# Four pairs of places for the loads of the target sums, and one-hots kept in 8 bits

## The chip, the cores and the metric

The kernel runs on one core of a Trainium2 chip. The metric is the device time of one launch in microseconds (us), as the median of several runs. Lower is better.

## The reference

Four graph models run one after the other over the same graph of 3125 nodes and 100,000 edges, each followed by a residual sum and a layer norm. The part that matters here is the same in the last three models: each edge gets a score from its source row and its target row, the scores are turned into a softmax per target, and the weighted source rows are summed by target.

```
# second model (8 heads of 16)
k_j = k[src] + e;  v_j = v[src] + e
logits = sum(q[dst] * k_j, -1) / sqrt(C)
alpha  = ex / denom[dst]                       # softmax over the edges of one target
agg    = segment_sum(alpha[..., None] * v_j, dst, n)
# third model: one weight per edge
out = segment_sum(proj[src, edge_type] * attn_mean[:, None], dst, n)
# fourth model, two layers (4 heads of 32)
out = segment_sum(alpha[:, :, None] * xl[src], dst, n)
```

## The kernel before

The edges are sorted by target once. They lie in G = 52 groups of 16 columns of 128 edges; U = 4 columns are one block, so there are T = 4 blocks in a group and 208 blocks in all. Every block's edges have targets in few tiles of 128 nodes, so a one-hot matrix (edge by position in the target's tile, 128 x 4 x 128) moves rows between edges and nodes as a product on TensorE.

Each of the last three models (the fourth has two layers, so four times in all) runs two long loops:

- `scores(...)`, with the tags l1s (second model), l2s, l31s and l32s. GpSimd gathers the source rows of a block (L999, four indirect DMAs per block). VectorE builds the block's one-hot in 16 bits in one of two buffers `OH16[b]` (L986); TensorE turns it (L1102), ScalarE copies the turned one to `OHT` (L1157), TensorE multiplies it with the node table (L1108), and VectorE forms the scores. SyncE stores the rows to `scr_spill` (L1216). Only in the second model ScalarE also loads edge attributes (L1160) and copies them after TensorE turned them (L1117, L1165), TensorE multiplies them (L1123), and SyncE stores the 16-bit one-hots to `scr_hot` (L1203). There VectorE waits, before it overwrites `OH16[b]`, until the store that reads it has landed (`s_hot`).
- `aggregate(...)`, with the tags l1g, l2g, l31g and l32g, which sums over the target's edges. A step takes block k of two neighbouring groups (e = 0, 1); there are T = 4 steps in a turn, and M = 26 turns, so 104 steps. SyncE loads for each step the rows (256 KB per group, L1468) and the one-hots (128 KB per group, L1470): four DMAs. VectorE multiplies the rows by the weights (L1372, in l2g L1376, two per step), ScalarE copies the weights beside them (L1456) and widens the one-hots to 32 bits (L1458, two per step), TensorE multiplies (L1443, eight products, 16 instructions), and VectorE adds the four results out of PSUM into `SUMS` (L1392, four per step). VectorE does step k+1's multiplications before it adds step k's results. At the start of each turn VectorE loads the turn's tile numbers into registers.

The places for the loads are two pairs: `slot(k, e) = (2k + e) % 4`. SyncE loads step k+2 once step k's rows and one-hots have been read:

```
def turn_of(m, last):
    for k in range(T):
        sp.wait_ge(s_v.sem, ready(m, k, 1))
        sp.wait_ge(s_oh.sem, m * (2 * T) + (2 * k + 2))
        load(m + k // 2, (k + 2) % T)
```

The order on every engine is written out by hand; semaphores hold the engines together.

Of the kernel before, what the change touches and what calls it, by code (L numbers as in the profile page):

```python
# [11 lines left out]
P = 128  # L12
# [9 lines left out]
U = 4  # L22
# [79 lines left out]
def gnn_kernel(nc, A, out):  # L102
    ctx = ExitStack()
    with ctx:
# [43 lines left out]
        d_msg = nc_dram("tab_msg", [NPAD * TYPES, 2 * D])  # L148
        d_spill = nc_dram("spill", [G, P, C, D])
        d_attr = nc_dram("attr", [G, P, C, ED])  # L150
        d_hot = nc_dram("hot", [G, P, C, P], BF16)


        X = sb("x", [P, NT, D])
# [32 lines left out]
        def over(buf, at, shape, dt=F32, parts=P):  # L187

            n = 1
            for s in shape:  # L190
                n *= s
            if dt in (BF16, U16):
                v = buf[0:parts, at:at + (n + 1) // 2].bitcast(dt)[:, 0:n]
            else:
                v = buf[0:parts, at:at + n]
                if dt != F32:
                    v = v.bitcast(dt)
            if len(shape) == 1:
                return v
            names = "abcd"[:len(shape)]  # L200
            sizes = {m: s for m, s in zip(names[1:], shape[1:])}
            return v.rearrange(f"p ({' '.join(names)}) -> p {' '.join(names)}", **sizes)
# [767 lines left out]
        IDX = over(XT, T * U * (2 * D + ED), [T, U], U32)  # L970
        OH = over(FW, 0, [2, U, P])
        OH16 = over(FW, 0, [2, U, P], BF16)
        OHT = over(FW, 1024, [2, U, P])
        ATT = over(FW, 2048, [2, U, P], F32, ED)
        SUM = over(FW, 3072, [2, U, D])
# [33 lines left out]
        def scores(tag, kind, table, width, qw):  # L1009
# [12 lines left out]
            landed = 16 * U  # L1022
            s_attr = [sem(f"{tag}_attr{k}") for k in range(T)]
            s_hot, s_gate3 = [sem(f"{tag}_hot{b}") for b in range(2)], sem(tag + "_gate3")
            ops = {"mha": 3, "rules": 6, "gatv2": 4}[kind]

            def turned(b):
# [7 lines left out]
            with sem.block() as block:  # L1035
# [11 lines left out]
                def _(dve):  # L1047
# [7 lines left out]
                    with dve.Fori(0, G) as i:  # L1055
                        t = Step(s_v, i, T * ops)
                        for k in range(T):
                            b = k % 2
                            dve.wait_ge(s_ohT.sem, i * T + k + 1)
                            if mha:  # L1060
                                dve.wait_ge(s_hot[b].sem, i * (T // 2 * 16) + (k // 2 * 16 + 16))
                            one_hot(dve, OH16[:, b, :, :], dl, i * C + (k + 2) * U).then_inc(s_oh.sem, 1)
                            dve.wait_ge(s_land[k].sem, i * landed + (s_land[k].n + landed))
                            dve.wait_ge(s_q.sem, i * T + k + 1)
# [89 lines left out]
                @block.scalar  # L1154
                def _(act):
                    def copy_one_hots(b):
                        act.activation(OHT[:, b, :, :], turned(b), ACT.Copy).then_inc(s_ohc.sem, 1)  # L1157

                    def load_attrs(i, k):
                        act.dma_start(RING2[:, k, :, :], d_attr[bass.ds(i, 1), :, k * U:(k + 1) * U, :]  # L1160
                                      .rearrange("g p c d -> (g p) c d")).then_inc(s_attr[k].sem, 16)

                    def copy_attrs(b, n):
                        act.wait_ge(s_at.sem, n)
                        act.activation(ATT[:, b, :, :].rearrange("p a d -> p (a d)"), PS[0:ED, 6 + b, :], ACT.Copy)\  # L1165
                           .then_inc(s_atc.sem, 1)

                    def turn_of(i, left):
                        for k in range(T):
                            b, g, n = k % 2, (k + 1) // T, (k + 1) % T  # L1170
                            if mha and g < left:
                                copy_attrs(1 - b, i * T + k + 2)
                                if g + 1 < left:
                                    load_attrs(i + g + 1, n)
                            act.wait_ge(s_ohT.sem, i * T + k + 3)
                            act.wait_ge(s_q.sem, i * T + k + 1)
                            copy_one_hots(b)

                    if mha:
                        for k in range(T):  # L1180
                            load_attrs(0, k)
                    for b in range(2):
                        act.wait_ge(s_ohT.sem, b + 1)
                        copy_one_hots(b)
                    if mha:
                        copy_attrs(0, 1)
                        load_attrs(1, 0)
                    with act.Fori(0, G - 2) as i:
                        turn_of(i, 3)
                    turn_of(G - 2, 2)  # L1190
                    turn_of(G - 1, 1)

                @block.sync
                def _(sp):
# [3 lines left out]

                    def keep_one_hots(i, k):
                        b = k % 2  # L1200
                        sp.wait_ge(s_oh.sem, i * T + (k + 1))
                        sp.sem_inc(s_gate3.sem, 1)
                        sp.dma_start(d_hot[bass.ds(i, 1), :, k * U:(k + 1) * U, :].rearrange("g p c d -> (g p) c d"),  # L1203
                                     OH16[:, b, :, :]).then_inc(s_hot[b].sem, 16)

                    def turn_of(i, last):
                        for k in range(T):
# [120 lines left out]
                    act.activation(XS, XS, ACT.Exp, scale=-scale if own else scale).then_inc(s_a.sem, 1)  # L1328


        VIN = over(XT, 0, [T, U, D])
        MSG = over(XT, 2048, [T, U, D + HD])
        OH4, OH8 = over(FW, 0, [T, U, P]), over(TT, NT * (D + HD), [T, U, P])
        OHB = over(TT, NT * (D + HD) + T * U * P, [T, U, P], BF16)

        SUMS = over(TT, 0, [NT, D + HD]), over(FW, T * U * P, [NT, D + HD])

        def aggregate(tag, heads, add, eps=0.0):
# [2 lines left out]

            sem = Phase()
            s_v, s_sum = sem(tag + "_v"), sem(tag + "_sum")
            s_land = [sem(f"{tag}_land{n}") for n in range(T)]
            s_end, s_own = sem(tag + "_end"), sem(tag + "_own")
            W = D + (HD if heads else 0)
            loops = heads and not add
            landed = 32
            s_oh, s_gate = sem(tag + "_oh"), sem(tag + "_gate")
            s_hot = [sem(f"{tag}_hot{n}") for n in range(T)]  # L1350
# [12 lines left out]
            with sem.block() as block:  # L1363
                @block.vector
                def _(dve):
                    def build(t, m, k):
                        for e in range(2):
                            n, g = slot(k, e), m * 2 + e
                            dve.wait_ge(s_land[n].sem, m * landed + (16 * (k // 2) + 16))
                            if heads:  # L1370
                                la = head(LA[:, bass.ds(g, 1), k * U:(k + 1) * U, 0:heads])
                                t.inc(dve.tensor_tensor(MSG[:, n, :, 0:D].rearrange("p a (h c) -> p a h c", h=heads),  # L1372
                                                        VIN[:, n, :, :].rearrange("p a (h c) -> p a h c", h=heads),
                                                        bc(la, 3, D // heads), ALU.mult))
                            else:
                                t.inc(dve.tensor_tensor(MSG[:, n, :, 0:D], VIN[:, n, :, :],  # L1376
                                                        bc(ALPHA[:, bass.ds(g * C + k * U, U)], 2, D), ALU.mult))

                    def turn_of(m, last):
# [68 lines left out]
                def _(act):  # L1448

                    with act.Fori(0, M) as m:  # L1450
                        for k in range(T):
                            act.wait_ge(s_sum.sem, m * T + (k - 1 + T))
                            for e in range(2):
                                n, nth = slot(k, e), 2 * k + e
                                if heads:
                                    act.activation(MSG[:, n, :, D:W], head(LA[:, bass.ds(m * 2 + e, 1), k * U:(k + 1) * U, :]), ACT.Copy)  # L1456
                                act.wait_ge(s_hot[n].sem, m * landed + (16 * (k // 2) + 16))
                                act.activation(hot(nth), OHB[:, n, :, :], ACT.Copy).then_inc(s_oh.sem, 1)  # L1458
# [5 lines left out]
                @block.sync  # L1464
                def _(sp):
                    def load(m, k):
                        for e in range(2):
                            sp.dma_start(VIN[:, slot(k, e), :, :], d_spill[bass.ds(m * 2 + e, 1), :, k * U:(k + 1) * U, :]  # L1468
                                         .rearrange("g p c d -> (g p) c d")).then_inc(s_land[slot(k, e)].sem, 16)
                            sp.dma_start(OHB[:, slot(k, e), :, :], d_hot[bass.ds(m * 2 + e, 1), :, k * U:(k + 1) * U, :]  # L1470
                                         .rearrange("g p c d -> (g p) c d")).then_inc(s_hot[slot(k, e)].sem, 16)

                    def turn_of(m, last):
                        for k in range(T):
                            if last and k >= 2:
                                continue
                            sp.wait_ge(s_v.sem, ready(m, k, 1))
                            sp.sem_inc(s_gate.sem, 1)
                            sp.wait_ge(s_oh.sem, m * (2 * T) + (2 * k + 2))
                            sp.sem_inc(s_gate.sem, 1)  # L1480
                            load(m + k // 2, (k + 2) % T)

                    for k in range(2):
                        load(0, k)
                    with sp.Fori(0, M - 1) as m:
                        turn_of(m, False)
                    turn_of(M - 1, True)


        QT0 = QT[:, 0:NT * (D + 1)].rearrange("p (t q) -> p t q", q=D + 1)  # L1490
# [748 lines left out]
```

## Time and profile before

| | |
|---|---|
| median of 3 runs | 9996.98 us (9988.94 to 10003.8) |
| the profiled execution's own time | 9972.85 us |
| its span | 9971.1 us |
| VectorE busy | 6783.1 us, 68% |
| TensorE busy (matmul) | 5012.1 us, 50% |
| GpSimd busy | 5008.1 us, 50% |
| ScalarE busy | 2745.2 us, 28% |
| DMA moved | 1163.93 MB, mean 117 GB/s |

The span is one execution on the chip, from first to last instruction. No engine is busy throughout: the program is a chain of stages with different limits, so the shares above say little about one stage. Most rows below are therefore cut to one stage by a window of time. "Idle before" is the time for which an engine stood still, and the releaser is what ended it.

### The profile page before, as it was taken

To read this page: it belongs to the slowest core of one execution; us is meant where nothing else is said; L and a number is where in the kernel's file an instruction comes from. 1 tells how busy PE (TensorE), PEld (TensorE's weight loads), DVE (VectorE), ACT (ScalarE), POOL (GpSimd) and SP (SyncE) were. 2 spreads that over 40 slices of the span, in tenths; PEclk is the share of its full clock that TensorE was granted. 3 is DMA by queue.
4 is the path that set the end of the run, shared out by engine and by line. 5 is a ranking of instruction groups with operands and counts; after the bars stand their busy time and mean duration, and the time that the engine had idled before them with its cause. 6 is when DMAs were issued, how large, how long until landed. Compare 5 with 4: busy or idle time off the path is not lost. (4 is left out here: it accounts for less than half of the span.)

```text
span 9971.1 us, 134288 instructions
## 1 busy us (share of the span) xinstructions
PE 5012.1 (50%) x26043; PEld 4108.4 (41%) x26044; DVE 6783.1 (68%) x15119; ACT 2745.2 (28%) x6155; POOL 5008.1 (50%) x5134
## 2 busy tenths in 40 slices
PE   0110145555657888464655554354444364444455
PEld 0110124444626667364234444353444354444444
DVE  9969946666745666675236666777777777777767
ACT  5412225555721222242111111231111142111133
POOL 0037767777766777200027776005777502777700
PEclk9555556666656676698885666795555597555578
DMA  0002222222246777382985555362344274444446
GB/s 13 0 17 50 50 52 51 51 51 51 51 43 196 206 204 205 92 249 67 253 232 154 156 155 138 120 209 76 99 100 100 70 232 132 100 103 101 103 146 193
DMA packets 1108547, 1163.93 MB, mean 117 GB/s; under 512 B 134742, under 2 KB 865663, under 8 KB 1108467
## 3 DMA queue, kind: packets, MB, share of 16 engines
q1 hardware_dynamic: 787779, 670.12, 22.3%
q0 software_dynamic: 187936, 413.32, 18.7%
q10 hardware_dynamic: 132752, 79.71, 2.7%
q14 instruction: 64, 0.52, 0.0%
q8 instruction: 16, 0.26, 0.0%
HBM read 775.30 MB, written 387.30 MB: 117 GB/s over the span
## 5 line engine op out<-in xcount | busy, mean ns | idle before, releaser
L1108 PE MATMUL psum<-sb_qt,sb_fw 128*128 x6688 | 1713.3, 431 | 1782.4 <-DVE sb_xt L994 1757.9
L999 POOL DMA_INDIRECT sb_xt<-scr_tab_xl,sb_xt x1664 | 1658.9, 997 | 1618.8 <-DVE sb_xt L994 1136.1
L1108 PEld LDWEIGHTS psum<-sb_qt,sb_fw 128*128 128x128 f32 x6688 | 1458.4, 306 | 2015.7 <-issue 2015.7
L1157 ACT ACTIVATE sb_fw<-psum 128x512 f32<-128x512 bf16 x840 | 501.4, 597 | 3748.2 <-PE psum L1102 3748.2
L999 POOL DMA_INDIRECT sb_xt<-scr_tab_dst,sb_xt x880 | 844.4, 960 | 284.4 <-issue 261.1
L999 POOL DMA_INDIRECT sb_xt<-scr_tab_kv,sb_xt x832 | 811.2, 975 | 285.3 <-issue 228.2
L999 POOL DMA_INDIRECT sb_xt<-scr_tab_msg,sb_xt x832 | 802.1, 964 | 299.7 <-issue 225.7
L593 POOL DMA_INDIRECT sb_la<-in_edge_attr,sb_kept x672 | 705.0, 1049 | 284.3 <-issue 219.5
L986 DVE TENSOR_TENSOR sb_fw<-sb_iota,sb_dl 128x512 bf16<-128x512 bf16 x840 | 582.7, 694 | 79.1 <-issue 49.4
L1078 DVE TENSOR_TENSOR sb_fw<-sb_xt,psum 128x512 f32<-128x512 f32 x416 | 285.4, 686 | 458.2 <-DMA sb_xt<-scr_tab_xl,sb_xt 456.0
L485 PE MATMUL psum<-sb_ident,sb_tt 128*128 128x128 f32 x448 | 108.5, 423 | 960.1 <-DVE sb_tt L455 789.9
L1372 DVE TENSOR_TENSOR sb_xt<-sb_xt,sb_la 128x512 f32<-128x512 f32 x624 | 422.9, 691 | 247.3 <-DMA sb_xt<-scr_spill 159.9
L1443 PE MATMUL psum<-sb_xt,sb_fw 128*128 128x136 f32 (+1 forms) x3328 | 451.8, 291 | 271.8 <-DVE sb_xt L1372 103.1
L1696 PE MATMUL psum<-sb_xt,sb_fw 128*128 128x130 f32 x1768 | 359.5, 366 | 455.1 <-ACT sb_fw L1741 455.1
L1443 PEld LDWEIGHTS psum<-sb_xt,sb_fw 128*128 128x128 f32 x3328 | 412.6, 197 | 311.0 <-ACT sb_fw L1458 293.1
L1443 PE MATMUL psum<-sb_xt,sb_tt 128*128 128x136 f32 (+1 forms) x3328 | 446.7, 288 | 180.6 <-DVE sb_tt L1392 93.6
L1102 PE MATMUL psum<-sb_ident,sb_fw 128*128 128x128 bf16 x3360 | 494.6, 297 | 81.3 <-DVE sb_fw L986 81.3
L1696 PEld LDWEIGHTS psum<-sb_xt,sb_fw 128*128 128x128 f32 x1768 | 308.3, 262 | 505.2 <-DVE sb_acc L1643 268.6
L1443 PEld LDWEIGHTS psum<-sb_xt,sb_tt 128*128 128x128 f32 x3328 | 405.4, 194 | 221.2 <-ACT sb_tt L1458 219.2
L485 PEld LDWEIGHTS psum<-sb_ident,sb_tt 128*128 128x128 f32 x448 | 86.9, 222 | 981.3 <-DVE sb_tt L455 794.9
L471 ACT ACTIVATE sb_tt<-sb_tt 128x1024 f32<-128x1024 f32 x278 | 293.8, 1057 | 554.4 <-DVE sb_tt L461 500.8
L1102 PEld LDWEIGHTS psum<-sb_ident,sb_fw 128*128 128x128 bf16 x3360 | 374.3, 139 | 172.1 <-DVE sb_fw L986 86.6
(412 smaller groups left out, 11194.7 us busy)
## 6 DMA issues: line engine op xcount, KB each, us to landing
sb_xt<-scr_spill SPq DMA_DIRECT2D x832, 256.0 KB, 3.7
scr_spill<-sb_xt SPq DMA_DIRECT2D x624, 256.0 KB, 2.4
sb_tt<-scr_hot SPq DMA_DIRECT2D x832, 128.0 KB, 3.6
scr_spill<-sb_tt SPq DMA_DIRECT2D x208, 256.0 KB, 2.7
scr_tab_msg<-sb_fw SPq DMA_DIRECT2D x50, 1024.0 KB, 9.3
scr_tab_msg<-sb_fw ACTq DMA_DIRECT2D x25, 2048.0 KB, 13.3
scr_attr<-sb_la SPq DMA_DIRECT2D x208, 128.0 KB, 1.8
sb_xt<-scr_attr ACTq DMA_DIRECT2D x208, 128.0 KB
```

Of the source, the lines that this page charges most:

```text
L471: s_a.inc(act.activation(words_out(s), words_in(s), ACT.Copy))
L485: m = pe.transpose(psum(b)[:, c * P:(c + 1) * P], t[:, c * P:(c + 1) * P], ident[:, :])
L593: pool.indirect_dma_start(out=ATTRS[:, slot, j, :], out_offset=None, in_=A["edge_attr_64"][:, :], in_offset=bass.IndirectOffsetOnAxis(ap=r ...
L986: return eng.tensor_tensor(to, bc(iota16[:, :], 1, U), bc(labels[:, bass.ds(at, U)], 2, P), ALU.is_equal)
L999: pool.indirect_dma_start(out=ring[:, j, :], out_offset=None, in_=table, in_offset=bass.IndirectOffsetOnAxis(ap=idx[:, j:j + 1], axis=0))\
L1078: t.link(dve, dve.tensor_tensor(SUM[:, b, :, :], x, q[:, :, 0:D], ALU.add))
L1102: m = pe.transpose(turned(b)[:, j, :], OH16[:, b, j, :], ident16[:, :])
L1108: m = pe.matmul(qps(b)[:, j, 0:qw], OHT[:, b, j, :], qt[:, bass.ds(tiles[j], 1), :].rearrange("p a q -> p (a q)"), start=True, stop=True)
L1157: act.activation(OHT[:, b, :, :], turned(b), ACT.Copy).then_inc(s_ohc.sem, 1)
L1372: t.inc(dve.tensor_tensor(MSG[:, n, :, 0:D].rearrange("p a (h c) -> p a h c", h=heads), VIN[:, n, :, :].rearrange("p a (h c) -> p a h c", ...
L1443: ins = pe.matmul(sums(k)[:, j, 0:W], hot(2 * k + e)[:, j, :], MSG[:, slot(k, e), j, 0:W], start=e == 0, stop=e == 1)
L1696: m = pe.matmul(sums[:, j, 0:W0], HOT[:, k, j, :], RA[:, k, j, :], start=True, stop=True)
```

## The change

The one-hots in `scr_hot` become 8-bit numbers. In the scores of the second model ScalarE makes them, from the 16-bit one-hot, right after it has copied the turned one; SyncE stores the 8-bit buffer, and VectorE now waits for ScalarE's copy instead of the store. ScalarE waits for the earlier store from the same 8-bit buffer. In the sums there are four pairs of places, one for each step of a turn: two in the old place and two in `KEPT`, which is free by then. One DMA brings a step's rows of both groups and one its one-hots. SyncE loads step k of the next turn when step k of this one has been read.

```diff
-        d_hot = nc_dram("hot", [G, P, C, P], BF16)
+        d_hot = nc_dram("hot", [G, P, C, P], U8)
...
+        OHB = over(FW, 512, [2, U, P], U8)
...
                             if mha:
-                                dve.wait_ge(s_hot[b].sem, i * (T // 2 * 16) + (k // 2 * 16 + 16))
+                                dve.wait_ge(s_byte.sem, i * T + k + 1)
...
+                    def bytes_of(b):
+                        act.activation(OHB[:, b, :, :], OH16[:, b, :, :], ACT.Copy).then_inc(s_byte.sem, 1)
...
                             copy_one_hots(b)
+                            if mha and (left > 1 or k < T - 2):
+                                act.wait_ge(s_hot[b].sem, i * (T // 2 * 16) + (k // 2 * 16 + 16))
+                                bytes_of(b)
...
-                        sp.wait_ge(s_oh.sem, i * T + (k + 1))
+                        sp.wait_ge(s_byte.sem, i * T + (k + 1))
...
-                                     OH16[:, b, :, :]).then_inc(s_hot[b].sem, 16)
+                                     OHB[:, b, :, :]).then_inc(s_hot[b].sem, 16)
...
-        VIN = over(XT, 0, [T, U, D])
+        VINS = over(XT, 0, [T, U, D]), over(KEPT, 0, [T, U, D])
...
-        OHB = over(TT, NT * (D + HD) + T * U * P, [T, U, P], BF16)
+        OHBS = over(TT, NT * (D + HD) + T * U * P, [T, U, P], U8), over(KEPT, T * U * D, [T, U, P], U8)
...
+            places = lambda arrays, k: arrays[k // 2][:, 2 * (k % 2):2 * (k % 2) + 2, :, :]
...
                     def load(m, k):
-                        for e in range(2):
-                            sp.dma_start(VIN[:, slot(k, e), :, :], d_spill[bass.ds(m * 2 + e, 1), :, k * U:(k + 1) * U, :]
-                                         .rearrange("g p c d -> (g p) c d")).then_inc(s_land[slot(k, e)].sem, 16)
-                            sp.dma_start(OHB[:, slot(k, e), :, :], d_hot[bass.ds(m * 2 + e, 1), :, k * U:(k + 1) * U, :]
-                                         .rearrange("g p c d -> (g p) c d")).then_inc(s_hot[slot(k, e)].sem, 16)
...
+                        pair = lambda table: table[bass.ds(m * 2, 2), :, k * U:(k + 1) * U, :].rearrange("g p c d -> p g c d")
+                        sp.dma_start(places(VINS, k), pair(d_spill)).then_inc(s_land[k].sem, 16)
+                        sp.dma_start(places(OHBS, k), pair(d_hot)).then_inc(s_hot[k].sem, 16)
+
+                    for k in range(T):
+                        load(0, k)
+                    with sp.Fori(0, M - 1) as m:
                         for k in range(T):
...
                             sp.wait_ge(s_v.sem, ready(m, k, 1))
                             sp.sem_inc(s_gate.sem, 1)
                             sp.wait_ge(s_oh.sem, m * (2 * T) + (2 * k + 2))
                             sp.sem_inc(s_gate.sem, 1)
-                            load(m + k // 2, (k + 2) % T)
...
+                            load(m + 1, k)
```

SyncE in the loop of the sums, before: one step with its four loads. `sb_xt` holds the rows, `sb_tt` the one-hots.

```order
L1468 ISA
L1468 DMA sb_xt<-scr_spill 128x512
L1470 REGISTER_ALU
L1470 DMA sb_tt<-scr_hot 128x512
L1468 ISA
L1468 DMA sb_xt<-scr_spill 128x512
L1470 REGISTER_ALU
L1470 DMA sb_tt<-scr_hot 128x512
L1477 REGISTER_ALU
```

And now, two steps: the third and fourth pair of places lie in `sb_kept`.

```order
L1483 ISA
L1483 DMA sb_xt<-scr_spill 128x2x512
L1484 DMA sb_tt<-scr_hot 128x2x512
L1490 REGISTER_ALU
L1492 REGISTER_ALU
L1483 ISA
L1483 DMA sb_kept<-scr_spill 128x2x512
L1484 DMA sb_kept<-scr_hot 128x2x512
L1490 REGISTER_ALU
```

Four issues a step have become two, each twice as wide, and a step's places are filled again only for the next turn.

ScalarE in the loop of the second model's scores, before: two blocks.

```order
L1157 ACTIVATE sb_fw<-psum 128x512
L1165 ACTIVATE sb_fw<-psum 64x512
L1160 ISA
L1160 DMA sb_xt<-scr_attr 128x256
L1175 REGISTER_ALU
L1157 ACTIVATE sb_fw<-psum 128x512
L1165 ACTIVATE sb_fw<-psum 64x512
```

And now:

```order
L1161 ACTIVATE sb_fw<-psum 128x512
L1186 ISA
L1164 ACTIVATE sb_fw<-sb_fw 128x512
L1172 ACTIVATE sb_fw<-psum 64x512
L1167 ISA
L1167 DMA sb_xt<-scr_attr 128x256
L1182 REGISTER_ALU
L1161 ACTIVATE sb_fw<-psum 128x512
L1164 ACTIVATE sb_fw<-sb_fw 128x512
L1172 ACTIVATE sb_fw<-psum 64x512
```

The copy into 8 bits (L1164, from and to `sb_fw`) stands between a block's turned one-hot (L1161, before L1157) and the next block's attributes (L1172, before L1165).

## Rows read from the trace of the kernel before

**Rows 1.** Windows: scores l1s, sums l1g, table stores; columns in the first line.

```profile
core 0: us, PE busy (x) PEld busy (x) DVE busy (x) ACT busy (x) POOL busy (x), PEclk, DMA share, GB/s
3100.00:4000.00 900.00, 751.66 (x4226) 622.68 (x4226) 591.73 (x1056) 199.14 (x353) 685.52 (x705) 0.70 0.70 205
4230.00:4550.00 320.00, 219.44 (x1634) 199.42 (x1633) 232.35 (x615) 153.74 (x408) 0.00 (x0) 0.99 0.80 249
4750.00:5080.00 330.00, 219.60 (x473) 93.39 (x473) 74.54 (x136) 56.79 (x108) 6.91 (x24) 0.83 0.95 265
```

**Rows 2.** Line L1392 in l1g, l2g, l31g, l32g: ns min/median/max, first to last start.

```profile
L1392 DVE TENSOR_TENSOR sb_tt<-sb_tt,psum x208: 286/295/298, 4230.4 to 4552.6; 128x136 f32 x104
...
L1392 DVE TENSOR_TENSOR sb_tt<-sb_tt,psum x208: 277/286/290, 6371.5 to 6690.7; 128x128 f32 x104
...
L1392 DVE TENSOR_TENSOR sb_tt<-sb_tt,psum x208: 285/295/298, 8004.8 to 8326.0; 128x136 f32 x104
...
L1392 DVE TENSOR_TENSOR sb_tt<-sb_tt,psum x208: 286/296/298, 9585.9 to 9912.8; 128x136 f32 x104
```

**Rows 3.** Waits, l1g, 4230 to 4550: us in total, times, longest.

```profile
ACT sb_tt L1458 <- DMA sb_tt<-scr_hot: 83.2, 102, 2.1
...
DVE sb_xt L1372 <- DMA sb_xt<-scr_spill: 59.5, 120, 1.5
```

**Rows 4.** Timeline of l1g, SyncE's issues and VectorE: start, us, engine.

```profile
4401.08 0.33 SPq L1468 DMA_DIRECT2D sb_xt<-scr_spill  x1
...
4402.13 0.33 SPq L1468 DMA_DIRECT2D sb_xt<-scr_spill  x1
...
4406.19 1.46 DVE L1372 TENSOR_TENSOR sb_xt<-sb_xt,sb_la 128x512 f32<-128x512 f32 x2 [1.45 <-DMA sb_xt<-scr_spill]
```

**Rows 5.** Line L1468 in l1g.

```profile
DMA to landing us min/median/max: 2.9/3.8/5.1
```

**Rows 6.** Timeline of l1g, VectorE, around the start of a turn.

```profile
4252.23 0.29 DVE L1392 TENSOR_TENSOR sb_tt<-sb_tt,psum 128x136 f32 x1
...
4254.67 1.29 DVE L1372 TENSOR_TENSOR sb_xt<-sb_xt,sb_la 128x512 f32<-128x512 f32 x2 [1.46 <-issue]
4255.89 0.29 DVE L1392 TENSOR_TENSOR sb_tt<-sb_tt,psum 128x136 f32 x1
...
4256.82 0.69 DVE L1372 TENSOR_TENSOR sb_xt<-sb_xt,sb_la 128x512 f32<-128x512 f32 x1
4257.68 0.69 DVE L1372 TENSOR_TENSOR sb_xt<-sb_xt,sb_la 128x512 f32<-128x512 f32 x1 [0.17 <-DMA sb_xt<-scr_spill]
4258.45 0.29 DVE L1392 TENSOR_TENSOR sb_tt<-sb_tt,psum 128x136 f32 x1
```

**Rows 7.** Timeline of l1g, TensorE, the same stretch.

```profile
4256.10 2.12 PE L1443 MATMUL psum<-sb_xt,sb_fw 128*128 128x136 f32 x16 [1.47 <-DVE sb_xt L1372]
```

**Rows 8.** DMA queues: packets, MB, share of 16 engines; l1g, l1s, l31s (7000 to 7800).

```profile
q1 hardware_dynamic: 58328, 79.62, 80.4%
...
q10 hardware_dynamic: 25344, 23.08, 8.5%
...
q1 hardware_dynamic: 80256, 39.86, 18.1%
```

**Rows 9.** Line L1458 in l1g, ns min/median/max.

```profile
L1458 ACT ACTIVATE sb_tt<-sb_tt x104: 614/630/632, 4230.4 to 4549.2; 128x512 f32<-128x512 bf16 x104
```

**Rows 10.** Waits, l1s, 3100 to 4000.

```profile
POOL sb_xt L999 <- issue: 193.2, 634, 0.3
...
DVE sb_fw L986 <- DMA scr_hot<-sb_fw: 10.2, 13, 1.3
```

**Rows 11.** Timeline of one block of l1s.

```profile
3502.42 0.60 ACT L1157 ACTIVATE sb_fw<-psum 128x512 f32<-128x512 bf16 x1 [4.12 <-PE psum L1102]
...
3503.28 0.59 ACT L1165 ACTIVATE sb_fw<-psum 64x512 f32<-64x512 f32 x1 [0.26 <-PE psum L1117]
...
3505.25 2.07 PE L1123 MATMUL psum<-sb_tt,sb_fw 64*128 64x128 f32 x8
```

More of the change, by code:

```diff
@@ L193, in over @@
                 v = buf[0:parts, at:at + (n + 1) // 2].bitcast(dt)[:, 0:n]
+            elif dt == U8:
+                v = buf[0:parts, at:at + (n + 3) // 4].bitcast(dt)[:, 0:n]
             else:
@@ L1024, in scores @@
             s_hot, s_gate3 = [sem(f"{tag}_hot{b}") for b in range(2)], sem(tag + "_gate3")
+            s_byte = sem(tag + "_byte")
             ops = {"mha": 3, "rules": 6, "gatv2": 4}[kind]
@@ L1184, in _ @@
                         copy_one_hots(b)
+                        if mha:
+                            bytes_of(b)
                     if mha:
@@ L1343, in aggregate @@
             s_v, s_sum = sem(tag + "_v"), sem(tag + "_sum")
-            s_land = [sem(f"{tag}_land{n}") for n in range(T)]
+            s_land = [sem(f"{tag}_land{k}") for k in range(T)]
             s_end, s_own = sem(tag + "_end"), sem(tag + "_own")
@@ L1347, in aggregate @@
             loops = heads and not add
-            landed = 32
+            landed = 16
+            places = lambda arrays, k: arrays[k // 2][:, 2 * (k % 2):2 * (k % 2) + 2, :, :]
             s_oh, s_gate = sem(tag + "_oh"), sem(tag + "_gate")
-            s_hot = [sem(f"{tag}_hot{n}") for n in range(T)]
+            s_hot = [sem(f"{tag}_hot{k}") for k in range(T)]
             hot = lambda n: OH4[:, n] if n < T else OH8[:, n - T]
@@ L1368, in build @@
                             n, g = slot(k, e), m * 2 + e
-                            dve.wait_ge(s_land[n].sem, m * landed + (16 * (k // 2) + 16))
+                            if e == 0:
+                                dve.wait_ge(s_land[k].sem, m * landed + landed)
                             if heads:
@@ L1372, in build @@
                                 t.inc(dve.tensor_tensor(MSG[:, n, :, 0:D].rearrange("p a (h c) -> p a h c", h=heads),
-                                                        VIN[:, n, :, :].rearrange("p a (h c) -> p a h c", h=heads),
+                                                        places(VINS, k)[:, e, :, :].rearrange("p a (h c) -> p a h c", h=heads),
                                                         bc(la, 3, D // heads), ALU.mult))
                             else:
-                                t.inc(dve.tensor_tensor(MSG[:, n, :, 0:D], VIN[:, n, :, :],
+                                t.inc(dve.tensor_tensor(MSG[:, n, :, 0:D], places(VINS, k)[:, e, :, :],
                                                         bc(ALPHA[:, bass.ds(g * C + k * U, U)], 2, D), ALU.mult))
@@ L1456, in _ @@
                                     act.activation(MSG[:, n, :, D:W], head(LA[:, bass.ds(m * 2 + e, 1), k * U:(k + 1) * U, :]), ACT.Copy)
-                                act.wait_ge(s_hot[n].sem, m * landed + (16 * (k // 2) + 16))
-                                act.activation(hot(nth), OHB[:, n, :, :], ACT.Copy).then_inc(s_oh.sem, 1)
+                                if e == 0:
+                                    act.wait_ge(s_hot[k].sem, m * landed + landed)
+                                act.activation(hot(nth), places(OHBS, k)[:, e, :, :], ACT.Copy).then_inc(s_oh.sem, 1)
                     if loops:
@@ L1466, in load @@
                     def load(m, k):
-                        for e in range(2):
-                            sp.dma_start(VIN[:, slot(k, e), :, :], d_spill[bass.ds(m * 2 + e, 1), :, k * U:(k + 1) * U, :]
-                                         .rearrange("g p c d -> (g p) c d")).then_inc(s_land[slot(k, e)].sem, 16)
-                            sp.dma_start(OHB[:, slot(k, e), :, :], d_hot[bass.ds(m * 2 + e, 1), :, k * U:(k + 1) * U, :]
-                                         .rearrange("g p c d -> (g p) c d")).then_inc(s_hot[slot(k, e)].sem, 16)
-                    def turn_of(m, last):
+                        pair = lambda table: table[bass.ds(m * 2, 2), :, k * U:(k + 1) * U, :].rearrange("g p c d -> p g c d")
[4 more added lines that the diff above has]
+                    with sp.Fori(0, M - 1) as m:
                         for k in range(T):
-                            if last and k >= 2:
-                                continue
                             sp.wait_ge(s_v.sem, ready(m, k, 1))
@@ L1480, in turn_of @@
                             sp.sem_inc(s_gate.sem, 1)
-                            load(m + k // 2, (k + 2) % T)
[L1483 to L1487, printed above, removed]
+                            load(m + 1, k)
         QT0 = QT[:, 0:NT * (D + 1)].rearrange("p (t q) -> p t q", q=D + 1)
```

## The prediction

> **What bounds the kernel now.** I read the windows by stage first, because no engine is busy throughout. Scores and sums have different limits. In the second model's scores (l1s) GpSimd was busy 685.52 of 900 us [rows 1] and spent 193.2 us between two gathers in gaps of 0.3 us that nothing but its own issue explains [rows 10]: 879 of 900 us, so it issues gathers almost without a pause. TensorE was near it: 751.66 of 900 us, at a granted clock of 0.70, a mixture of its two levels. DMA had a share of 0.70.
>
> In the sums (l1g) no engine is full: VectorE 232.35 and TensorE 219.44 of 320 us, granted clock 0.99, DMA share 0.80 at 249 GB/s [rows 1]. The waits say what is missing: ScalarE waited 83.2 us for one-hots before one of its two output tiles alone, VectorE 59.5 us for rows, in 120 separate waits [rows 3]. So the sums wait for loads. Is that bandwidth or the order of issue? The timeline answers. SyncE issued a step's two row loads at 4401.08 and 4402.13, and VectorE stood idle for 1.45 us until it started on both at 4406.19 [rows 4]. A load lands a median 3.8 us after its issue, at most 5.1 [rows 5]. With two steps' places, the round trip from "read" over "issued" to "landed" (0.4 + 1.05 + 3.8 + the multiplications, about 6.3 us in all) has to fit in two steps, and two steps are just that long. DMA meanwhile is a fifth of the time idle. It is latency with too few places, on top of a high load.
>
> The four sums take, from the first addition to nearly the last, 322.2, 319.2, 321.2 and 326.9 us [rows 2]: 1289.5 us, less 0.5 us each for the two additions between the points compared, so 1287.5 us for 4 x 103 steps, 3.125 us a step and 12.5 us a turn of four.
>
> **The change: the sums.** With four pairs of places a load has four steps for its round trip, over 10 us against at most 5.1 + 1. The waits for loads go, and what is late next has to be found.
>
> VectorE alone: additions 4255.89 to 4256.82 are 0.93 us, two multiplications without a wait 4254.67 to 4255.89 are 1.22 us [rows 6], so a step is at least 2.15 us; I take 2.2. The step in which a turn starts holds the loading of the registers, 1.46 us of idle "issue": 4252.23 to 4255.89 is 3.66 us, without any DMA wait [rows 6]. This stays.
>
> VectorE and TensorE together: TensorE started step k's products at 4256.10, 0.21 us after the multiplications had ended (4255.89), took 2.12 us [rows 7], and the additions started at 4258.45: 0.23 us later. So step k's additions can't start before its multiplications' end + 2.56 us, whatever the loads do. Follow a turn from its first additions at 0: the second additions at 2.56 (product), the third at 4.76 (2.2 after these, and also 2.56 after the second's multiplications at 2.2), the fourth at 7.32 (product again: its multiplications ended at 4.76), the next turn's first at 7.32 + 3.66 = 10.98. So 11.0 us a turn where it was 12.5. The 0.17 us wait for rows at 4257.68 [rows 6] cost nothing for this reason.
>
> ScalarE: two conversions of 0.630 us [rows 9] and two small copies fit in 2.2 us. It may start two steps ahead of TensorE, so it isn't late. Reading 8 bits instead of 16 I cost at the same 0.630 us; at double it would need about 2.8 us a step, 11.2 a turn, which moves 5 us in each sum.
>
> DMA: in l1g it did 0.804 x 16 x 320 = 4116 engine-us for 320/3.125 = 102.4 steps, 40.2 a step (256 packets of 2 KB, 256 of 1 KB, and 16 small completion packets for each of four DMAs: 576, and 58328/102.4 is 570) [rows 8]. A 1 KB packet: attribute loads, 0.085 x 16 x 900 / 25344 = 48 ns, completions included. A 512 B packet: row stores of l31s, 0.181 x 16 x 800 / 80256 = 29 ns [rows 8]. 256 x (48 - 29) ns = 4.9 engine-us less, so 35.3 a step, 2.2 us on 16 engines with no gap. At the 0.95 share that the table stores reached [rows 1] that is 2.3 us, against 2.75 us of a step. The DMAs are hidden even then, with a share of about 0.80 as now. Issue: two DMAs a step instead of four, about half a microsecond apart (two of one kind 1.05 apart [rows 4]); it was hidden and stays so.
>
> Sum: 4 x (25 turns x 11.0 + 7.3) = 1129 us against 1287.5: 158 us less. The first loads of a sum move the same bytes before the first multiplication. I keep back 2 us a sum, by choice, for loads later than all this: 150 us.
>
> **The change: the scores of the second model.** VectorE's wait for the one-hot store goes: 10.2 us in 900 [rows 10], 12 us over the 208 blocks. It was hidden, since VectorE waits for gathers afterwards anyway: 0. New is ScalarE's copy to 8 bits, which no row shows; the nearest is L1458's 0.630 us for 128x512 out of SBUF. It stands before the next block's attributes, and TensorE waits for those: in the block shown, ScalarE would copy from 3.02 to 3.65 instead of starting the attributes at 3503.28, so these end at about 3504.3, and TensorE needs them at 3505.25 [rows 11]. That is 1 us of room at the low clock. Where the clock is high TensorE comes sooner, but then GpSimd is the limit. Behind the copy queue also an attribute load (issued four blocks ahead) and the new wait for the store two blocks earlier. This comes about 1.8 us later in a block than VectorE's old wait, of which the longest was 1.3 us, so it should be met. Value 0. Bounds: -12 us, and +131 us (208 x 0.63) if the copy pushes every block. Halving the store takes load from DMAs that aren't the limit.
>
> **Result.** The profiled execution took 9972.85 us; 9972.85 - 150 = 9823. The median of the runs shown is 24 us above it, so 9996.98 - 150 = 9847 us.
>
> **Rivals.**
> (1) DMA stays the limit: halved rows cost as much as whole ones (40.2 engine-us a step) and a lone queue gets no further than a share of 0.85: 2.96 us a step, 11.8 a turn, 0.7 x 25.75 x 4 = 72 us less; 9925. For it: 0.80 is high already and the 0.95 came from two queues. Against: the idle fifth falls where nothing is queued.
> (2) ScalarE's copy is on the path in l1s: +131, so 9978. Against it stands the room above.
> (3) Deeper than forecast, because the product's 2.56 us is partly overlapped in a way I don't see: every inner step 2.2, a turn 10.3, another 0.7 x 103 = 72 us; 9775. The steps argue against it.
> (4) Slower: the paired loads. Each now alternates between two groups of `scr_spill` that lie 1 MiB apart (128 x 16 x 128 x 4 bytes), and each step's two groups land as one, so the first multiplication waits for both. If the packets become dearer by this, the sums are DMA-bound again. It decides where a step's 35.3 engine-us become 47.5 (3.125 x 16 x 0.95), 1.35 times as dear. At 1.45 times a step is 3.37 us, +0.24 x 412 = +100 us, 10097. For it: no row shows such a pattern, and the sums are the heaviest reads in the trace. Against: within a group the old loads step 8 KB from partition to partition and do well.
>
> In the Trainium skill, "DMA: Bandwidth & Descriptors", section "Latency and other measured facts", gives for copies whose rows lie 512 KiB apart 207 GB/s and for 2 MiB 164, 1.26 times as dear. By that estimate 35.3 becomes 44.5 engine-us, 2.93 us a step at 0.95, and about 80 us would be saved instead of 150. No trace here shows it, and these rows alternate rather than march at that pitch.
>
> **Chances.** Forecast 0.70; its own range, with some waits left or none kept back, is 9825 to 9880. (1) 0.11, with what lies between; (2) 0.07; (3) 0.05; (4) 0.07. The range is 9800 to 9930: it takes in the forecast and (1), and leaves out (2), (3) and (4), 0.19 together. A measurement here tells 0.2%, 20 us, from nothing. Faster: forecast, (1), (3) and some of (2), 0.88; the same: most of (2), 0.05; slower: (4), 0.07.
>
> **What would show it.** In the changed profile: additions 11.0 us a turn apart; waits of L1372's and L1458's successors for `scr_spill` and `scr_hot` near zero; VectorE waiting for TensorE instead, in every second step; sums of about 282 us; DMA share near 0.80 with about 545 packets a step. In l1s: the loop no longer than before, the new copy near 0.63 us, no wait of TensorE for the attributes' copy. It is wrong if landing times rise above 10 us, if DMA share reaches its ceiling with VectorE still waiting, or if l1s grows.

## The result and the profile after

| | before | after |
|---|---|---|
| median, us | 9992.96 (9987.77 to 10003.8, 4 runs) | 9851.32 (9850.03 to 9857.05, 4 runs) |
| span of the profiled execution, us | 9971.1 | 9848.2 |
| DMA moved, MB | 1163.93 | 1095.70 |

The ratio of after to before is 0.9858, 95% interval 0.9841 to 0.9875: 141.6 us less. The prediction said 9847 us.

The profiled execution of the kernel before took 9972.85 us, which is under all four runs of its median; it is not one of them. The changed kernel's (9850.03) is one of its four. So the two traces differ by 122.9 us where the medians differ by 141.6.

The changed kernel's additions are line L1406 (L1392 before), its multiplications L1386 (L1372), its products L1457 (L1443). The view of L1406 in the four sums, l1g to l32g in this order, answers to [rows 2]; "first to last start" again gives the length of each loop:

```profile
L1406 DVE TENSOR_TENSOR sb_tt<-sb_tt,psum x208: 285/296/298, 4232.7 to 4517.9; 128x136 f32 x104
...
L1406 DVE TENSOR_TENSOR sb_tt<-sb_tt,psum x208: 277/289/290, 6338.8 to 6617.5; 128x128 f32 x104
...
L1406 DVE TENSOR_TENSOR sb_tt<-sb_tt,psum x208: 286/296/298, 7932.3 to 8218.1; 128x136 f32 x104
...
L1406 DVE TENSOR_TENSOR sb_tt<-sb_tt,psum x208: 285/296/298, 9494.8 to 9790.3; 128x136 f32 x104
```

285.2, 278.7, 285.8 and 295.5 us: 1145.2 in all where it was 1289.5. The sums give 144.3 us. Of the 122.9 us between the traces, that is more than all: the last scores take 16 us more (below), and 5 us more are spread over the rest. The windows of the changed kernel (scores l1s, then the sums; columns as in [rows 1]):

```profile
3100.00:4000.00 900.00, 755.64 (x4205) 624.97 (x4205) 588.15 (x1052) 278.40 (x525) 686.09 (x702) 0.70 0.67 192
4234.00:4514.00 280.00, 221.09 (x1616) 203.09 (x1615) 220.96 (x607) 139.92 (x404) 0.00 (x0) 0.96 0.77 231
6340.00:6617.00 277.00, 213.82 (x1638) 196.18 (x1636) 222.09 (x612) 116.03 (x202) 0.00 (x0) 0.98 0.77 234
7935.00:8215.00 280.00, 220.78 (x1616) 202.93 (x1615) 220.99 (x607) 139.80 (x403) 0.00 (x0) 0.96 0.77 229
9497.00:9787.00 290.00, 226.68 (x1620) 209.80 (x1618) 222.56 (x607) 140.18 (x404) 0.00 (x0) 0.94 0.74 222
```

VectorE is now busy 79% of a sum (221 of 280 us) where it was 73%; DMA's share is 0.77, as before within a little, with less to move in less time. In the scores nothing moved but ScalarE's own time (199 to 278 us) and DMA's share. The largest waits in l1g against [rows 3]:

```profile
ACT sb_xt L1470 <- PE psum L1457: 140.1, 101, 3.8
PEld psum L1457 <- ACT sb_tt L1473: 50.1, 25, 2.1
PE psum L1457 <- DVE sb_xt L1386: 46.7, 45, 1.9
DVE sb_xt L1386 <- issue: 36.3, 25, 1.5
PEld psum L1457 <- issue: 27.2, 67, 1.0
DVE sb_tt L1406 <- PE psum L1457: 22.5, 49, 1.5
```

No compute engine waits for a DMA any more in the windows of the four sums. ScalarE now waits for products (it may be only two steps ahead), and VectorE for two things: "issue" once a turn, 25 times, and for TensorE 49 times, about every second step. That is the pattern worked out in the prediction. The timeline of VectorE shows a turn of it:

```profile
4265.01 0.29 DVE L1406 TENSOR_TENSOR sb_tt<-sb_tt,psum 128x136 f32 x1
...
4267.57 0.30 DVE L1406 TENSOR_TENSOR sb_tt<-sb_tt,psum 128x136 f32 x1 [0.35 <-PE psum L1457]
...
4269.70 0.30 DVE L1406 TENSOR_TENSOR sb_tt<-sb_tt,psum 128x136 f32 x1
...
4272.25 0.30 DVE L1406 TENSOR_TENSOR sb_tt<-sb_tt,psum 128x136 f32 x1 [0.32 <-PE psum L1457]
...
4274.69 1.29 DVE L1386 TENSOR_TENSOR sb_xt<-sb_xt,sb_la 128x512 f32<-128x512 f32 x2 [1.47 <-issue]
4275.91 0.29 DVE L1406 TENSOR_TENSOR sb_tt<-sb_tt,psum 128x136 f32 x1
```

The first additions of the steps lie 2.56, 2.13, 2.55 and 3.66 us apart: 10.90 us, where 10.98 was forecast (2.56, 2.2, 2.56, 3.66).

It is not the pattern of every turn. In l1g six of the 25 turns take 11.9 to 12.0 us, 1.0 us more. TensorE's timeline right after the turn above shows what happens in one of them:

```profile
4272.07 2.12 PE L1457 MATMUL psum<-sb_xt,sb_fw 128*128 128x136 f32 x16
4276.12 2.81 PE L1457 MATMUL psum<-sb_xt,sb_fw 128*128 128x136 f32 x16 [1.93 <-DVE sb_xt L1386]
4278.72 4.89 PE L1457 MATMUL psum<-sb_xt,sb_tt 128*128 128x136 f32 x32
```

Sixteen instructions took 2.12 us, and after an idle 1.93 us the next sixteen 2.81, the next thirty-two 4.89. The granted clock of this turn is 0.86, and that of the whole l1g 0.96 where it was 0.99: behind the idle stretch TensorE fell to the lower of its two levels (1.2 GHz) for a few microseconds. Turns of this kind number 6, 4, 6 and 11 in the four sums, and together they cost about 26 us. The others take 10.90, 10.72, 10.90 and, in l32g, 11.11 us. Before, clocks fell too, but less: the four sums had 0.99, 0.99, 1.00 and 0.97.

The DMA queue and the landing of the paired loads in l1g, against [rows 5, 8]:

```profile
q1 hardware_dynamic: 53750, 64.68, 76.6%
```

```profile
DMA to landing us min/median/max: 3.7/4.6/5.4
```

0.766 x 16 x 280 / 101.1 steps = 33.9 engine-us a step (forecast 35.3). A paired load of rows takes longer to land than a single one did, a median 4.6 us against 3.8 and at most 5.4 against 5.1, and nobody waits for it. (Only the loads that are issued one after the other ahead of a sum's first step take longer, up to 8.1 us.)

One stretch is longer. The gathers of the last scores (l32s) span 1073.2 us before (8403.7 to 9476.9) and 1089.3 after (8296.4 to 9385.7), 16 us, in code that the change doesn't touch. The experiments come back to it.

### The profile page after: what moved, and what is told of

It reads as the page before. It is cut to its first block and busy times, and to the rows that moved or that the text cites. A ratio compares the mean times of both kernels' runs of the same rounds, so it can differ in the third digit from the quotient of the medians.

```text
span 9848.2 us, 131574 instructions
## 1 busy us (share of the span) xinstructions
PE 5032.2 (51%) x26043; PEld 4134.5 (42%) x26044; DVE 6748.2 (69%) x15119; ACT 2792.5 (28%) x6363; POOL 5028.5 (51%) x5134
## 2 busy tenths in 40 slices
DMA packets 1095234, 1095.70 MB, mean 111 GB/s; under 512 B 121431, under 2 KB 852352, under 8 KB 1095156
## 5 line engine op out<-in xcount | busy, mean ns | idle before, releaser
L1002 POOL DMA_INDIRECT sb_xt<-scr_tab_xl,sb_xt x1664 | 1675.7, 1007 | 1543.0 <-DVE sb_xt L997 1051.2
L1161 ACT ACTIVATE sb_fw<-psum 128x512 f32<-128x512 bf16 x840 | 501.6, 597 | 3694.0 <-PE psum L1106 3694.0
L1457 PE MATMUL psum<-sb_xt,sb_fw 128*128 128x136 f32 (+1 forms) x3328 | 465.6, 296 | 251.1 <-DVE sb_xt L1386 129.1
L1457 PEld LDWEIGHTS psum<-sb_xt,sb_fw 128*128 128x128 f32 x3328 | 423.2, 201 | 291.4 <-ACT sb_tt L1473 203.1
L1457 PE MATMUL psum<-sb_xt,sb_tt 128*128 128x136 f32 (+1 forms) x3328 | 453.7, 293 | 38.8 <-DVE sb_xt L1386 27.1
L1457 PEld LDWEIGHTS psum<-sb_xt,sb_tt 128*128 128x128 f32 x3328 | 422.0, 201 | 70.8 <-issue 69.3
L1696 PE MATMUL psum<-sb_fw 125*128 x1768 | 390.1, 390 | 0.8 <-ACT sb_fw L1728 0.8
```

What stands on the lines that cost most here:

```text
L1002: pool.indirect_dma_start(out=ring[:, j, :], out_offset=None, in_=table, in_offset=bass.IndirectOffsetOnAxis(ap=idx[:, j:j + 1], axis=0))\
L1457: ins = pe.matmul(sums(k)[:, j, 0:W], hot(2 * k + e)[:, j, :], MSG[:, slot(k, e), j, 0:W], start=e == 0, stop=e == 1)
L1696: m = pe.matmul(rels(k)[:, j, 0:D + 1], ONET[0:ROWS, k, j, :], RELS[:, bass.ds(parts[j], 1), 0:D + 1].rearrange("p a q -> p (a q)"), start ...
```

## The experiments

The chips differ by about 20 us, so each kernel stands against the runs of before on its own chip, and times that were expected in microseconds of the first chip are compared by the ratio. The changed kernel's ratio is 0.9858.

| | run | median, us | before, us | ratio (95%) | four sums, us |
|---|---|---|---|---|---|
| e1 | four places, 16 bits | 9836.6 | 9974.9 | 0.9859 (0.9843 to 0.9876) | 1146.0 |
| e2 | two places, 8 bits | 9906.44 | 9974.9 | 0.9929 (0.9912 to 0.9945) | 1227.0 |
| e3 | two places, paired loads | 9972.61 | 9974.9 | 0.9998 (0.9988 to 1.0008) | 1292.4 |
| e4 | four places, four loads | 9833.73 | 9974.9 | 0.9859 (0.9843 to 0.9876) | 1142.1 |
| e5 | the byte copy twice | 9833.5 | 9970.2 | 0.9861 (0.9846 to 0.9877) | 1144.1 |
| e6 | tile numbers late | 9697.32 | 9970.2 | 0.9723 (0.9710 to 0.9737) | 1010.5 |
| e8 | one-hots loaded twice | 9846.87 | 9970.2 | 0.9874 (0.9856 to 0.9892) | 1155.3 |
| e9 | a pause before l32s | 9980.04 (one run) | 9970.2 | none | 1285.8 |
| e10 | numbers late, two places | 9950.85 | 9975.85 | 0.9975 (0.9966 to 0.9985) | 1272.1 |
| e11 | numbers late, 16 bits | 9698.54 | 9975.85 | 0.9720 (0.9703 to 0.9738) | 1010.8 |

The last column adds up the four spans of the additions' line, each from its first to its last start, in the profiled execution.

### e1: the depth alone

```diff
-        OHBS = over(TT, ..., [T, U, P], U8), over(KEPT, T * U * D, [T, U, P], U8)
+        OHBS = over(TT, ..., [T, U, P], BF16), over(KEPT, T * U * D, [T, U, P], BF16)
```

and the scores of before.

> Four pairs of places and paired loads as in the changed kernel, but the one-hots stay in 16 bits and the second model's scores are those of before. Theory (the round trip of a load through too few places held the sums back): the loads need 40.2 engine-us a step, 2.51 us on 16 engines, under the 2.73 us a step of the changed kernel; if the queue gets to a share of 0.92 nearly the whole gain comes, 9850 to 9880 us, and VectorE waits for loads for under 10 us a sum. Rival (the bytes are the gain, DMA is the limit at a share of 0.80 to 0.85): 11.8 to 12.5 us a turn, 9920 to 9990 us, with waits for loads in every turn.

138 us less than before: all of the gain within its interval (0.9859 of the first chip's 9992.96 is 9852 us, as expected). The window of its l1g (columns as above):

```profile
4230.00:4513.00 283.00, 223.39 (x1625) 205.62 (x1624) 221.97 (x610) 140.26 (x404) 0.00 (x0) 0.96 0.87 274
```

DMA goes to a share of 0.87 and 274 GB/s, and still VectorE waits for no load. The rival that the bytes are the gain is out.

### e2: the bytes alone

```diff
-        OHB = over(TT, NT * (D + HD) + T * U * P, [T, U, P], BF16)
+        OHB = over(TT, NT * (D + HD) + T * U * P, [T, U, P], U8)
```

in the sums of before, with the scores of the changed kernel.

> 8-bit one-hots with ScalarE's copy as in the changed kernel, but the sums with two pairs of places and four loads a step as before. Theory (round trip): the landing gets a little shorter, 3.8 to perhaps 3.4 us, so 0.1 to 0.2 us a step: 9910 to 9965 us, DMA share falls to about 0.73. Rival (bytes): the DMAs need 2.2 us instead of 2.5, so 0.3 us a step, and the gain is about that of the changed kernel, 9850 to 9880.

68.5 us less, half of the gain. By the ratio that is 9922 us on the first chip, within what was expected for the round trip. DMA's share in l1g fell to 0.72, yet ScalarE and VectorE still wait for loads. The landing of the row loads shows how the bytes act (line of the row loads in l1g; before, [rows 5], the median was 3.8):

```profile
DMA to landing us min/median/max: 2.8/3.3/5.1
```

Half a microsecond less on a round trip that has two steps to hide in is 0.25 us a step if all of it counted, 103 us for 412 steps; the sums lost 62.5 us, 0.15 a step. The two parts of the change don't add up: depth gives 138 us, bytes give 68, both together 142.

### e3: the pairing alone

```diff
+                        at2 = 2 * (k % 2)
+                        sp.dma_start(VIN[:, at2:at2 + 2, :, :], pair(d_spill)).then_inc(s_land[at2].sem, 16)
+                        sp.dma_start(OHB[:, at2:at2 + 2, :, :], pair(d_hot)).then_inc(s_hot[at2].sem, 16)
```

Each engine then waits once a step for both groups (not shown).

> The kernel before with two loads a step that bring both groups, in two pairs of places, 16 bits. Theory: the last rows of a step are issued 1.05 us earlier, but a paired load lands later (4.6 us in the changed kernel against 3.8) and the first multiplication waits for both groups; 9970 to 10010 us, no change. Rival (the four issues of a step are the limit): 0.5 us a step less, 9800 to 9900. Rival (paired rows 1 MiB apart are dearer): over 10020.

No difference in time. The rows of two groups, 1 MiB apart in one load, cost the sums nothing that counts (1292.4 against 1289.5 us). The DMA engines' share in l1g is 0.84 where it was 0.80, about 5% more engine time a step.

### e4: four places without the pairing

```diff
+                        for e in range(2):
+                            sp.dma_start(places(VINS, k)[:, e, :, :], one(d_spill, e)).then_inc(s_land[k].sem, 16)
+                            sp.dma_start(places(OHBS, k)[:, e, :, :], one(d_hot, e)).then_inc(s_hot[k].sem, 16)
```

> The changed kernel with four loads a step, one for each group, into the same four pairs of places. Theory: depth alone counts, so within 10 us of the changed kernel, 9842 to 9862 us, and no wait for loads in the sums. Rival (pairing matters): over 9880 us, SyncE's issues too late.

The same ratio as the changed kernel's. (9833.73 on this chip stands for 9851 on the first.) Pairing is worth nothing, here with four issues a step on SyncE.

### e5: the copy to 8 bits twice

```diff
                     def bytes_of(b):
+                        act.activation(OHX[:, b, :, :], OH16[:, b, :, :], ACT.Copy)
                         act.activation(OHB[:, b, :, :], OH16[:, b, :, :], ACT.Copy).then_inc(s_byte.sem, 1)
```

> The changed kernel, but ScalarE makes the 8-bit copy of each of the second model's 208 blocks twice, the first time into a buffer that nothing reads. Theory (the copy has about 1 us of room in a block at the low clock): the second 0.55 to 0.62 us still fits nearly everywhere, 0 to 30 us over the changed kernel, so 110 to 145 us under the kernel before. Rival (the copy is on the path that sets the pace of the scores): 208 x 0.58 = 120 us more, the gain all but gone.

136.7 us under before, so as good as the changed kernel: the copy has room, twice over. What the trace of this run has for the copy, and for it in the changed kernel:

```profile
L1165 ACT ACTIVATE sb_fw<-sb_fw x208: 620/621/627, 3012.6 to 4071.4; 128x512 uint8<-128x512 bf16 x104
```

```profile
L1164 ACT ACTIVATE sb_fw<-sb_fw x208: 614/621/631, 3017.5 to 4077.7; 128x512 uint8<-128x512 bf16 x104
```

The loop of these scores spans 1064.0 us with two copies, 1065.2 with one, 1063.5 with none.

### e8: more bytes

```diff
                         sp.dma_start(places(OHBS, k), pair(d_hot)).then_inc(s_hot[k].sem, 16)
+                        sp.dma_start(MORE[:, 2 * k:2 * k + 2, :, :], pair(d_hot)).then_inc(s_hot[k].sem, 16)
```

on e1, 1 MB (1024 KB) a step where the kernel before loads 768. ScalarE waits for both loads of the one-hots before it converts them (not shown).

> Four pairs of places with 16-bit one-hots, and each step's one-hots are loaded a second time into places that nothing reads: 52.5 engine-us of DMA a step instead of 40.2. Theory (a lone queue can fill the engines to 0.95 and more once it is never empty): 3.28 to 3.45 us a step, 60 to 135 us over the kernel before. Rival (a lone queue stays at 0.85): 3.9 us a step, about 300 us over it.

Both theories missed, the forecast by over 180 us: it is 123 us under before. The window of its l1g and the queue in it:

```profile
4231.00:4513.00 282.00, 214.35 (x1619) 194.23 (x1620) 222.24 (x611) 143.19 (x404) 0.00 (x0) 1.00 1.06 371
```

```profile
q1 hardware_dynamic: 81656, 104.92, 106.8%
```

371 GB/s through one queue, at a "share" above 1. The share adds up the times of packets, and packets overlap; 81656 packets at 1.068 x 16 x 280 us are 58.6 ns each, and before they were 0.804 x 16 x 320 / 58328 = 70.6 ns: no fixed price either. So 1.0 isn't the ceiling, and 0.80 at 249 GB/s was far from it. This is where DMA comes in as a limit: in l1g ScalarE waited for one-hots 66.2 us before one output tile and 66.1 us before the other, and the third step of every turn takes about 2.81 us instead of 2.55, a turn 11.16 instead of 10.90. That l1g is no longer than in e1 even so (286.4 against 287.4 us) has another reason: TensorE's clock stayed at 1.00 in it and in l2g. In l31g and l32g it fell again, to 0.95, in 8 and 9 of 25 turns. All four sums together are 9 us longer than in e1. So the price of the extra bytes was small, but not nothing, and in part hidden by the clock.

### e6, e10, e11: the next thing in line

After the change one cost of a turn stands out, 1.47 us of "issue". It is the load of the tile numbers into registers, which has a line of its own in the trace of the changed kernel (l1g; DVEq is VectorE's sequencer, the part that hands it instructions):

```profile
L1007 DVEq TENSOR_LOAD <-sb_bt x25: 1096/1100/1107, 4240.6 to 4508.1; - x25
```

So VectorE's sequencer was given it after the first two multiplications (the lines are those of e10 and e11; e6 has the same order with one more `if`):

```diff
-                        tiles = tiles_of(dve, ENG.DVE, bt, m * (2 * C))
                         for k in range(T):
                             if k < T - 1:
                                 build(t, m, k + 1)
                             elif not last:
                                 build(t, m + 1, 0)
+                            if k == 0:
+                                tiles = tiles_of(dve, ENG.DVE, bt, m * (2 * C))
```

> The changed kernel, but VectorE's sequencer loads a turn's tile numbers after the turn's first two multiplications are issued, not before them. Theory A (the sequencer runs ahead of the engine, so the load lies beside the 1.28 us of multiplications): a turn of 10.9 us becomes 9.6 to 9.9, 100 to 130 us under the changed kernel, so 240 to 270 under the kernel before; TensorE's clock also falls less often. Theory B (the load waits until the engine is idle): nothing moves, within 10 us of the changed kernel.

272.9 us under before where the changed kernel is 141.6 under it: 131 us more, at the edge of what was expected. VectorE's timeline at the start of a turn:

```profile
4268.57 0.29 DVE L1409 TENSOR_TENSOR sb_tt<-sb_tt,psum 128x136 f32 x1
...
4269.79 1.29 DVE L1386 TENSOR_TENSOR sb_xt<-sb_xt,sb_la 128x512 f32<-128x512 f32 x2 [0.24 <-issue]
4271.53 0.30 DVE L1409 TENSOR_TENSOR sb_tt<-sb_tt,psum 128x136 f32 x1 [0.45 <-DVE sb_xt L1386]
```

The step is 2.96 us instead of 3.66 (4268.57 to 4271.53): 0.24 + 0.45 us of idle stand for 1.47, so the load lies in part beside the multiplications, and half of the idle time is gone. The turn is 9.81 us instead of 10.90; the rest of the 1.09 comes because TensorE has its products ready at the next additions, so only one step of a turn takes 2.56 us, not two. And in all four sums only the very first turn has a granted clock under 0.95, so the 26 us of slow turns are gone as well. Of the 134.7 us that the sums gain, that leaves about 109 for the shorter turn (100 turns of 1.09 us). Its l1g:

```profile
4224.00:4472.00 248.00, 214.33 (x1623) 194.42 (x1622) 221.45 (x609) 140.19 (x404) 0.00 (x0) 1.00 0.85 260
```

> The kernel before with only the edit of e6: a turn's tile numbers are loaded after its first two multiplications are issued. Theory (before, the round trip of the loads sets the pace; the idle time at a turn's start was time in which the loads caught up): most of it comes back as waits for loads, 0 to 50 us under the kernel before. Rival (the start of a turn is a cost of its own whatever the loads do): 100 to 135 us under it, as behind the change.

The same edit in the kernel before (a turn's tile numbers late, everything else as it was) is worth 25 us instead of 131, as expected. Its l1g is 320.7 us against 322.2, and VectorE waits for rows 119 times again, 55.6 us in all:

```profile
DVE sb_xt L1372 <- DMA sb_xt<-scr_spill: 55.6, 119, 1.9
```

> Four pairs of places, tile numbers late as in e6, but 16-bit one-hots and no copy to 8 bits. A step of e6 is 2.45 us. Theory (a lone queue moved 371 GB/s in e8): 786 KB in 2.45 us are 321 GB/s, so the loads keep up, and the time is that of e6 within 15 us, 258 to 288 us under the kernel before. Rival (8 bits pay once a turn is this short): waits for loads return, over 30 us slower than e6.

The edit of e6 on e1 gives the ratio of e6. At a turn of 9.8 us the loads keep up with 16-bit one-hots too:

```profile
4228.00:4476.00 248.00, 214.33 (x1621) 194.51 (x1622) 221.85 (x610) 140.18 (x404) 0.00 (x0) 1.00 0.94 313
```

313 GB/s at a share of 0.94. The best two kernels are e6 and e11 alike, and e11 needs no copy to 8 bits.

### e9: the last scores

```diff
+            if n == 2:
...
+                        dve.memset(over(FW, 0, [SEQ]), 0.0)
             scores(tag + "s", "gatv2", d_xl, D, D + 4)
```

> The kernel before with a pause on VectorE (one fill of 128x6656) right ahead of the last scores. In the kernels with two pairs of places the gathers of these scores span 1073 to 1079 us, in those with four 1088 to 1090. Theory (the pace of the gathers hangs on how GpSimd and VectorE happen to fall together): the pause changes the span by over 5 us, towards 1088 or away from it. Rival (the shorter sums themselves do it): it stays at 1073 to 1079.

The gathers span 1078.0 us, within the 1073 to 1079 of the other kernels with two pairs: the theory that the pace hangs on how GpSimd and VectorE happen to fall together gets no support from this one pause. The spans of this one loop over all kernels: two pairs of places 1073.2 (before), 1078.9 (e2), 1077.2 (e3), 1078.0 (e9), 1076.9 (e10); four pairs 1089.3 (after), 1088.4 (e1), 1089.7 (e4), 1085.8 (e5), 1088.2 (e6), 1089.6 (e8), 1089.1 (e11). That is hardly chance: 7 to 16 us are given back wherever there are four places. The length of the sums isn't it (e6 and e8 have very different ones), nor the bits, nor the pairing. The gathers themselves take longer: those of both layers together 1675.7 us after against 1658.9 before, in code that is the same. The same loop in the layer ahead of it (l31s) takes 1088 to 1091 us in every kernel, so it is rather the two-place kernels that get something in the last layer. The cause stays open.

## Why the prediction was right

- The bound before: loads with too few places for their round trip, not bandwidth. Shown by e1 (depth alone gives 138 us, with all the bytes) and by e8 (there were over 120 GB/s to spare). e2 fits it: fewer bytes land sooner, which gives 68 us, and waits for loads remain. e10 shows the other side: other work taken out of a turn comes back as waits for loads.
- What is late next: VectorE's own work with the product behind it, 2.56 + 2.2 + 2.56 + 3.66 us. Measured 2.56, 2.13, 2.55, 3.66 in a turn without a fall of the clock. This was the term that carried the number, and it could be read in the trace of before from a single turn.
- The 158 us of the sums: measured 144.3. The missing part is not what the prediction held back 8 us for. No load was late. TensorE's clock fell in 27 turns, about 26 us in all, which no step of the prediction had, and most of all in the last sum (295.5 us where 282 was forecast). Against that, turns without a fall were shorter than the 11.0 us forecast in three of the four sums (10.90, 10.72, 10.90), which hid about half of it. So the reserve was of the right order and wrong in kind, and that is luck.
- ScalarE's copy at nothing: right. It takes 0.621 us (0.63 estimated) and even two fit. VectorE's old wait for the store was worth nothing that shows in the loop's span either (1063.5 us with it, 1065.2 without).
- ScalarE reading 8 bits: 0.613 us against 0.630: right.
- DMA: 33.9 engine-us a step against 35.3, share 0.77 against 0.80: right. But the use made of it, a ceiling at a share of 0.95, is false, and so is the reading of 0.80 as engines that are idle a fifth of the time: e8 went to 1.07. Here it did no harm, since the step stayed clear of both. (The terms of the round trip, 0.4 + 1.05 + 3.8 + 1.22 for two multiplications, add to 6.5 us rather than 6.3; the argument stays.)
- Rival (1), a lone queue that ends at 0.85, and with it the part of its 0.11 that rested on bandwidth: excluded by e8 and e11. Rival (2), the copy on the path: excluded by e5. Rival (3), inner steps all at 2.2: the product's 2.56 held in all turns but the first of a sum (2.49 in l2g, whose products are narrower). Rival (4), dearer pairs: excluded by e3 and e4. The estimate from the Trainium skill ("DMA: Bandwidth & Descriptors", "Latency and other measured facts") of rows that cost 1.26 times as much at large pitch did not come true for two groups 1 MiB apart. In e3 it was 1.05 times.
- What it lacked: the last scores' longer gathers, 16 us in this trace. With the sums' 144.3 that makes 128 us, and the medians differ by 141.6; what the remaining 13 us are, no trace shows, since the two traces themselves differ by 122.9. For the profiled execution the forecast was 9823 us and the measurement 9850.03. So the mechanism is shown, but that the median agrees to 4 us is luck: 8 us too much gain was forecast, and the median of before came out 4 us lower with its fourth run.

## What to carry to other kernels

A DMA share of 0.8 with waits for loads is not a full DMA: compare the round trip (read, issue, land) with the number of steps that the buffers cover, and add depth before cutting bytes. When the waits are gone, work the next bound out as a recurrence over a turn from a stretch without waits in the old trace. Then look at what the new trace shows as "issue": a register load placed behind work already issued cost half of what it did in front (0.69 us of idle against 1.47), but moving it gave 25 us while the loads set the pace and 131 once they no longer did. And once depth is there, ask whether the cut in bytes still earns anything: here it didn't (e1, e11).

## What was unexpected of the hardware

- One hardware DMA queue (SyncE's) moved 371 GB/s of loads in rows of 2 KB and 1 KB, and the busy share of the DMA engines went to 1.07. The share adds up packets that overlap in time; it is no fraction of a ceiling.
- TensorE with an idle stretch of 1.93 us at each start of a turn, and one of 0.43 us in between, fell to 1.2 GHz in six of l1g's 25 turns (granted clock 0.96) and in 11 of l32g's (0.94). In e6 and e11, whose idle stretches in the sums are at most 0.8 us but for one of 1.07, it stayed at 1.00. It also stayed there in the first two sums of e8, where the longest was 1.6 us, and not in its last two, where it was 2.0. Pauses spread over the turn are no protection: e2's four sums have such pauses and 0.95 to 0.97, and the last sum of before has 0.97. Nor does the longest stretch decide alone: the second sum of e3 has one of 2.0 us and a clock of 1.00. What decides it was not tried.
- A sequencer's load of registers (1.10 us for 16 tile numbers) ran beside VectorE's multiplications that had been issued before it: 1.47 us of idle became 0.24 + 0.45.
